# Batch 1's projections moved into the attention heads of batch 0, heads unrolled, three probability buffers

**Trace summary.** How to read it: one execution, slowest core, us unless ns; L and a number is a source line. 1 busy time by engine, 2 the same in 40 slices (tenths; PEclk the granted TensorE clock), 3 DMA queues, 4 the chain that set the end, 5 groups by cost and what they waited for, 6 DMA issues and landing times.

```text
span 1390.5 us, 23058 instructions
## 1 busy us (share of the span) xinstructions
PE 1205.7 (87%) x7776; PEld 371.6 (27%) x7776; DVE 643.7 (46%) x1148; ACT 1151.5 (83%) x1390; POOL 124.7 (9%) x140
## 2 busy tenths in 40 slices
PE   0897589999989999989999899999899999987795
PEld 0443222222211222212222112222122222445563
DVE  5663234433333344434333333444333333498988
ACT  3563269999998999989999989999999999557472
POOL 3232120000000000000000000000000002130113
PEclk9999899999999999999999999999999999989997
DMA  5122210000010100000000101000000000000003
GB/s 176 46 74 69 82 40 24 24 24 24 24 32 19 33 29 29 24 24 23 23 24 23 30 20 34 29 28 24 24 23 24 23 23 1 1 1 1 0 16 106
DMA packets 31186, 45.08 MB, mean 32 GB/s; under 512 B 4663, under 2 KB 22967, under 8 KB 31095
## 3 DMA queue, kind: packets, MB, share of 16 engines
q1 hardware_dynamic: 31095, 43.73, 10.6%
HBM read 31.00 MB, written 12.58 MB: 31 GB/s over the span
## 4 chain that ended last, share of the span: by engine, by line
ACT 34%; issue 29%; PE 19%; DVE 12%; ACTq 2%; SPq 2%; DMA 1%; POOL 1%; DVEq 0%; POOLq 0%
ACT work L533 31%; PE ps L1244 6%; PE ps L1233 4%; PE ps L1132 3%; PE ps L1125 3%; DVE stats L653 3%; DVE work L1018 1%; PE ps L1252 1%; DVE v_sb L979 1%; DVE y_sb L979 1%; ACTq L530 1%; DMA k_parts<-parts 1%; DVE y_sb L697 1%; PE ps L1118 1%; PE ps L1152 1%
## 5 line engine op out<-in xcount | busy, mean ns | idle before, releaser
L533 ACT ACTIVATE work<-ps 128x1024 f32<-128x1024 f32 x1024 | 973.8, 1021 | 54.2 <-PE ps L1233 44.9
L1244 PE MATMUL ps<-work,v_head 128*32 128x512 f32 x4096 | 552.7, 612 | 0.5 <-ACT work L533 0.5
L1233 PE MATMUL ps<-q_three,k_three 64*128 64x512 f16 x2048 | 400.2, 389 | 72.7 <-ACT work L533 40.9
L790 DVE TENSOR_REDUCE group_max<-ps 128x2 f32<-128x1024 f32 x248 | 303.8, 1225 | 204.1 <-PE ps L1182 204.1
L1233 PEld LDWEIGHTS ps<-q_three,k_three 64*128 64x128 f16 x2048 | 97.9, 92 | 651.1 <-ACT work L533 602.0
L889 DVE COPY square<-ps 128x512 f32<-128x512 f32 x32 | 22.1, 691 | 308.9 <-PE ps L1244 308.9
L1244 PEld LDWEIGHTS ps<-work,v_head 128*32 128x32 f32 x4096 | 80.9, 108 | 131.7 <-issue 126.9
L318 POOL TENSOR_TENSOR v_head<-v_sb,one_col 128x256 f32<-128x256 f32 x32 | 19.6, 612 | 929.2 <-PE ps L1244 929.2
L1182 PE MATMUL ps<-group_sums,q_three 48*128 48x512 f16 x496 | 95.0, 380 | 0.0
L1118 PE MATMUL ps<-ident_sb,token 128*128 128x128 f32 x192 | 29.1, 301 | 53.5 <-DVE token L751 38.1
L441 ACT ACTIVATE square<-work 120x512 f32<-120x512 f32 x32 | 20.1, 628 | 54.9 <-DVE work L759 54.8
(11 more groups left out here) (148 smaller groups left out, 834.1 us busy)
## 6 DMA issues: line engine op xcount, KB each, us to landing
k_three<-k_parts SPq DMA_DIRECT2D x64, 128.0 KB
q_three<-q_parts SPq DMA_DIRECT2D x64, 128.0 KB
x_sb<-in_x SPq DMA_DIRECT2D x8, 512.0 KB, 8.6
k_three<-k_parts SPq DMA_DIRECT2D x64, 64.0 KB
out<-y_sb SPq DMA_DIRECT2D x8, 512.0 KB, 2.9
q_parts<-parts SPq DMA_DIRECT2D x16, 240.0 KB, 2.4
k_parts<-parts SPq DMA_DIRECT2D x16, 240.0 KB, 2.4
k_three<-k_parts SPq DMA_DIRECT2D x64, 60.0 KB
```

Of the source, the lines that this page charges most:

```text
L533: nc.scalar.activation(probs[:, kb % 4, :].rearrange("p (f a q) -> p f a q", f=2, a=2)[:, :, half, :], ps[:, half * 2:half * 2 + 2, :], AC ...
L790: nc.vector.tensor_reduce(group_max[:, m % 2, :, pair], ps[:, 4:6, :], AX_X, ALU.max).then_inc(s_gmax, 1)
L1233: last = nc.tensor.matmul(ps[:, half * 2 + n, :], kT[m % 3][rows, kb * P:(kb + 1) * P], qT[m % 3][rows, half * CT:(half + 1) * CT], start= ...
L1244: last = nc.tensor.matmul(ps[c * VW:(c + 1) * VW, 6 + m % 2, :], v_head[:, m % 2, kb, :], probs[:, kb % 4, c * CT:(c + 1) * CT], start=(kb ...
```

**Starting point.**

| | us |
|---|---|
| median of 3 executions (1393.21 to 1393.75) | 1393.35 |
| the profiled execution's own time | 1392.25 |
| its span | 1390.5 |
| TensorE (PE) busy, 87% | 1205.7 |
| ScalarE (ACT) busy, 83% | 1151.5 |
| VectorE (DVE) busy, 46% | 643.7 |
| GpSimd (POOL) busy, 9% | 124.7 |
| exponentials, L533 on ScalarE, 1024 of them | 973.8 |

**Computes.**

```python
v = _log_map(mu, layernorm(x))
def proj_h(w):
    hh = w.reshape(B, T, h, dh)
    sp = jnp.clip(hh[..., 1:], -5.0, 5.0)
    x0 = jnp.sqrt(1.0 + jnp.sum(sp ** 2, axis=-1, keepdims=True) + EPS)
    return jnp.transpose(jnp.concatenate([x0, sp], axis=-1), (0, 2, 1, 3))
q = proj_h(v @ Wq.T)
k = proj_h(v @ Wk.T)
vv = jnp.transpose((v @ Wv.T).reshape(B, T, h, dh), (0, 2, 1, 3))
sc = (-q[..., :1] k[..., :1] + q[..., 1:] k[..., 1:]) / dh ** 0.5     # einsum, per head
at = jax.nn.softmax(sc, axis=-1)
out = jnp.einsum('bhqk,bhkc->bhqc', at, vv)
attn = _project(_exp_map(mu, out @ Wo.T))
x = x + layernorm(attn)
xr, xk = mu_r * x' + (1 - mu_r) * x'_prev, mu_k * x' + (1 - mu_k) * x'_prev    # x' = layernorm(x)
x = x + layernorm(sigmoid(xr @ W_r.T) * (relu(xk @ W_k.T) ** 2 @ W_v.T))
```

**Modification.** The first loop over chunks, on every engine, now ends after batch 0 (`range(BC)`). Chunk c of batch 1 is worked on inside heads 3(c-4) to 3(c-4)+2, in three parts: its transposes and two projections in the first head, two projections and half of the values in the second, the other values and the norms in the third. TensorE's pieces stand behind the key blocks 8 to 14. The copies, casts and the root that ScalarE does for a chunk of batch 0 go to VectorE (`late_turned`, `late_clip`, `late_values`, `late_root`, whose inverse root comes from a bit pattern and three Newton steps), the squares to GpSimd (`late_square`). The stores follow the loads of later heads. Head 0's maxima come after batch 0's last chunk instead of between chunks. The loops over heads become straight code on all engines. There are three probability buffers in place of four, and `oT`, which had two buffers in `square`, has one of its own. Norms have their two halves of 256 tokens on rows of their own, so that four products cover 128 rows.

```diff
+PROBS = 3
+CH = CT // 2
@@ memory
-        work = sb("work", [P, 4 * T])
+        work = sb("work", [P, PROBS * T + 16])
-        oT = square[:, 0:2, :]
+        oT = sb("oT", [P, CT])
@@ sync
-            with sp.Fori(1, H // 3) as i:
-                for n in range(3):
-                    refill(i * 3 + n, 0, n)
...
+            for g in range(3, HEADS):
+                place_shift(g - 2, (g - 2) % 3)
+                sp.wait_ge(s_scores, (g - 2) * 2 * KB)
+                if g == H:
+                    batch_stored(1)
+                load_head(g // H, g % H, g % 3)
+                stored_late(g - 3)
@@ gpsimd
+            for g in range(HEADS - 1):
+                after(pool, s_pv, g * KB)
...
+                load_v(g + 1, (g + 1) % 2)
+                c, part = BC + g // 3, g % 3
+                if c < CHUNKS and part < 2:
+                    for t in (2 * part, 2 * part + 1):
+                        low_part(c, t, square)
+                        late_square(c, t)
+                elif c < CHUNKS:
+                    low_part0(c)
@@ scalar
-            for c in range(CHUNKS):
+            for c in range(BC):
                 make_square(c, 0)
                 part0(c, 0)
...
-                        if not first or kb >= 4:
-                            act.wait_ge(s_pv, g * KB + (kb - 3))
+                        after(act, s_pv, g * KB + kb - PROBS + 1)
...
             exps(0, True)
-            with act.Fori(0, HEADS // 2 - 1) as i:
-                exps(i * 2 + 1, False)
-                exps(i * 2 + 2, False)
+            for g in range(1, HEADS - 1):
+                exps(g, False)
             exps(HEADS - 1, False, True)
@@ vector
+            def late_clip(c, t, bank):
+
+                dve.wait_ge(s_proj, c * 4 + t + 1)
+                dve.wait_ge(s_norms, c)
+                nc.vector.tensor_scalar(square[0:SR, t, :], ps[0:SR, bank, :], -5.0 * SCALE, 5.0 * SCALE,
+                                        ALU.max, ALU.min).then_inc(s_clipped, 1)
+                dve.wait_ge(s_clipped, c * 4 + t + 1)
+                dve.wait_ge(s_store[t], 16 * c)
+                nc.vector.tensor_copy(parts[0:SR, t, 0, :], square[0:SR, t, :]).then_inc(s_p0, 1)
...
+            def head(g):
+
+                c, part = BC + g // 3, g % 3
+                spare = 6 + (g + 1) % 2
+                late_chunk = c < CHUNKS
+                if g > 0:
+                    copy_out(g - 1)
                 for pair in range(PAIRS):
...
+                if late_chunk and part == 0:
+                    late_turned(c, 0, spare)
+                    late_turned(c, 1, 4).then_inc(s_vT, 1)
+                if late_chunk and part == 2:
+                    late_values(c, 1, spare)
+                set_shift(g + 1, 5)
+                if g + 2 < HEADS:
+                    sum_groups(g + 2)
+                if late_chunk and part == 0:
+                    late_clip(c, 0, 5)
+                    late_clip(c, 1, 4)
+                if late_chunk and part == 1:
+                    late_clip(c, 2, 4)
+                    late_clip(c, 3, 5)
+                    late_values(c, 0, spare)
+                if late_chunk and part == 2:
+                    if c + 2 < CHUNKS:
+                        to_token(c + 2)
+                    late_root(c, 4)
@@ tensor
+            def late_piece(g, kb):
+
+                c, part = BC + g // 3, g % 3
+                spare = 6 + (g + 1) % 2
+                if c >= CHUNKS:
+                    return
+                if part == 0:
+                    if kb == 8:
+                        pe.wait_ge(s_token, c + 1)
+                        after(pe, s_out, g)
+                        late_turn(c, 0, spare)
+                    if kb == 9:
+                        pe.wait_ge(s_gmax, (g + 2) * PAIRS)
+                        late_turn(c, 1, 4).then_inc(s_tr, 1)
+                    if kb == 11:
+                        pe.wait_ge(s_vT, c + 1)
+                        pe.wait_ge(s_shrow, g + 2)
+                    if kb in (11, 12):
+                        late_project(c, 0, kb - 11, 5)
+                    if kb in (13, 14):
+                        late_project(c, 1, kb - 13, 4)
+                if part == 1:
+                    if kb == 9:
+                        pe.wait_ge(s_gmax, (g + 2) * PAIRS)
+                    if kb in (9, 10):
+                        late_project(c, 2, kb - 9, 4)
+                    if kb == 11:
+                        pe.wait_ge(s_shrow, g + 2)
+                    if kb in (11, 12):
+                        late_project(c, 3, kb - 11, 5)
+                    if kb == 13:
+                        pe.wait_ge(s_out, g)
+                    if kb in (13, 14):
+                        ins = by_token(spare, kb - 13, vT[:, c % 2], w_sb["v"])
...
+                if part == 2:
+                    if kb == 8:
+                        pe.wait_ge(s_out, g)
+                    if kb in (8, 9):
+                        ins = by_token(spare, kb - 6, vT[:, c % 2], w_sb["v"])
...
+                    if kb == 11:
+                        pe.wait_ge(s_gmax, (g + 2) * PAIRS)
+                        pe.wait_ge(s_square, c * 4 + 4)
+                        norm_tile(0, 4)
+                    if kb == 12:
+                        norm_tile(1, 4).then_inc(s_norms, 1)
...
-            with pe.Fori(0, (HEADS - 2) // 6) as i:
-                for n in range(1, 7):
-                    head(i * 6 + n, n, False, False, i * (2 * 16 * LOADS_Q) + loads_of(n + 1, LOADS_Q))
+            scores(0, 0, 0)
+            for g in range(HEADS):
+                head(g)
```

More of the change, by code:

```diff
@@ L9 @@
 F16 = mybir.dt.float16
+I32 = mybir.dt.int32
 ACT = mybir.ActivationFunctionType
@@ L43 @@
 G_FIRST, G_TURN = 1, 10
+PROBS = 3
+CH = CT // 2
+ROOT_GUESS = float(0x5F3759DF)
+ROOT_STEPS = 3
 X1_POOL = 2
@@ L50 @@
     (3, 0), (3, 1)))}
[L52 to L55, removed]
 def sandwich(nc, x, wq, wk, wv, wo, wr, wkf, wvf, mus, ident, headsum, sign, diag, out):
@@ L90, in sandwich @@
         o_heads = y_sb[:, :, :].rearrange("p a b -> p (a b)").rearrange(by_head, g=HEADS, k=KB)
-        work = sb("work", [P, 4 * T])
+        work = sb("work", [P, PROBS * T + 16])
         clipped = work[:, 0:T].rearrange("p (t n) -> p t n", t=4)
[L95 to L98, removed]
+        root, dim0 = (work[:, T + 2 * n * CH:T + 2 * (n + 1) * CH].rearrange("p (b n) -> p b n", b=2) for n in range(2))
+        parts0 = work[:, T + 4 * CH:T + 4 * CH + PARTS * CH].bitcast(F16).rearrange("p (b s n) -> p b s n", b=2, s=PARTS)
+        probs = work[:, 0:PROBS * T].rearrange("p (n q) -> p n q", n=PROBS)
         xT = work[:, 0:2 * KT * (CT + 1)].rearrange("p (b k t) -> p b k t", b=2, k=KT)
@@ L204, in store0, with store @@
                 for n, dst in enumerate((q_parts, k_parts)):
-                    sp.dma_start(dst[b, :, DH - 1, :, cc * CT:(cc + 1) * CT].rearrange("s h t -> h s t"),
-                                 parts0[n * VW:n * VW + H, c % 2, :, :]).then_inc(s_store0[c % 2], 16)
+                    for half in range(2):
+                        first = cc * CT + half * CH
+                        sp.dma_start(dst[b, :, DH - 1, :, first:first + CH].rearrange("s h t -> h s t"),
+                                     parts0_of(c)[(2 * n + half) * VW:(2 * n + half) * VW + H, :, :]
+                                     ).then_inc(s_store0[c % 2], 16)
+            def store(c, t):
+                b, cc = c // BC, c % BC
+                rows = (q_parts, k_parts)[t // 2][b, :, :, :, :].rearrange("s i h t -> (i h) s t")
+                sp.wait_ge(s_p0, c * 4 + t + 1)
+                sp.wait_ge(s_p1, c * 4 + t + 1)
+                sp.dma_start(rows[(t % 2) * SR:(t % 2 + 1) * SR, :, cc * CT:(cc + 1) * CT],
+                             parts[0:SR, t, :, :]).then_inc(s_store[t], 16)
             def load_head(b, h, buf):
@@ L233, in batch_stored @@
                 for t in range(4):
-                    sp.wait_ge(s_store[t], 16 * (BC * (b + 1) + (b == 0 and t < 2)))
+                    sp.wait_ge(s_store[t], 16 * BC * (b + 1))
                 for n in range(2):
-                    sp.wait_ge(s_store0[n], 32 * BC // 2 * (b + 1))
-            for c in range(CHUNKS):
-                b, cc = c // BC, c % BC
+                    sp.wait_ge(s_store0[n], 64 * BC // 2 * (b + 1))
+            for c in range(BC):
                 for t in range(4):
[L242 to L246, removed]
+                    store(c, t)
@@ L247, in _ @@
                     if t == 1 and c > 0:
                         store0(c - 1)
[L249 to L253, removed]
-            place_shift(0, 0)
[L255 to L262, removed]
@@ L264, in _ @@
-            with sp.Fori(1, H // 3) as i:
-                for n in range(3):
-                    refill(i * 3 + n, 0, n)
[L267 to L273, removed]
+            store0(BC - 1)
+            batch_stored(0)
+            sp.wait_ge(s_memset, N_MEMSET)
@@ new lines, in _, with stored_late @@
```

(240 more changed lines are left out.)

122 lines of the change are left out of this document (69 added, 53 removed).

**Effect.** The kernel now needs 2.8% less time.

The changed kernel takes 1353.62 us (median of 4, 1352.59 to 1354.66), beside 1393.28 us for the kernel before in the same comparison: a ratio of 0.9716, 95% interval 0.9699 to 0.9733, 39.7 us less.

A forecast was written before the change was run, and what follows sets the result against it. The prediction took ScalarE to bound the kernel from head 0 on. Its terms, -42 for the earlier start, -20 for the turns and +35 for the pieces, summed to -27, so 1366 us, range 1346 to 1388.

The forecast's parts named there:

- The earlier start of head 0: Ahead of head 0: its shift row goes out at about 151 us instead of 192.85, 42 us less.
- The turns of TensorE's loop over six heads: Where TensorE's loop turns round, ScalarE idles 5.1 us in all; unrolling removes four such turns, an estimated 20 us.
- the head of 30.99 us: On ScalarE: a steady head is 32 exponentials back to back, 30.7 us, and then a gap of 0.29 us.
- The pieces inside the heads: TensorE's 16 pieces per chunk: most delay the next scores by 0.5 to 0.6 us, adding 35 us in four chunks.
- the price of a projection step: On TensorE: one step is 0.86 us, since four instructions are two steps and take 1.72 us.
- The slack of a key block: On TensorE, in each key block: the 0.27 us for which it waits for ScalarE.
- Three probability buffers: In the heads: should cost nothing, as the weighing three blocks back is issued before the current block's scores.
- room for the moved work: On VectorE and GpSimd: both have room for the work moved to them; no size was given.

**Why the time fell by 40 us where 27 were forecast.**

The main cause of the measured 39.7 us is the straight code of the heads. The kernel before with its loops over heads written out, and nothing else changed, took 1357.16 us beside 1392.19, 35.0 less. That batch 1's projections left the stretch ahead of the heads is nearly cancelled by what they cost inside them: 51.7 us against 46.7. The forecast had 42 and 35 for these two; that both were about 10 us too small, with opposite signs, was luck.

- **The earlier start of head 0, forecast at 42 us less, was 51.7 us less.** The mechanism was right: head 0's shift row, the input that its first scores wait for, had to wait for head 0's loads, for eight maxima and then for a place behind the other loads. Its size was off. The forecast let the row go out at about 151 us, where it had gone out at 192.85; it went out at 135.08, but took 9.22 us to land in place of 1.71. Of the 16 us that it was early, 6.5 are the loads, which began at 106.66 us instead of 113.2, now that none of batch 1's work stands between the last steps of batch 0; the rest is the loads and the maxima, which took less than the forecast had left for them.
- **The turns of TensorE's loop over six heads, forecast at 20 us, cost 18.6 us.** In the trace of before, ScalarE lost 5.5, 5.2, 5.2 and 2.6 us at the four turns, from the starts of its exponentials, and at each TensorE itself waited 3.2 to 3.7 us for nothing that the trace shows. After the first three of them the granted clock was 0.50, the lower level of 1.2 GHz, over the next 4 us, and the weighing of a block took 1.93 us instead of 1.06; after the fourth, with a wait of 3.2 us, it stayed at 1.00, the level of 2.4 GHz, and that turn cost the 2.6 us. With TensorE's loop alone written out the kernel took 1373.28 us, 18.9 less than 1392.19. What TensorE waited for was not shown: no run had a shorter loop on it. The trace of before has a transfer of 16 KB of instructions that starts 1.2 to 1.8 us after each of TensorE's four branches, and TensorE's matmuls resume 1.5 to 1.7 us after its end. The section "Instruction fetch mechanics" of the Trainium skill's page "Runtime: NRT & Kernel Launch" says that a taken branch to code outside the window that is held makes the engine fetch before it goes on. It gives room for 2048 instructions for TensorE and 512 for most others. By that, an estimate: six heads are 6 x 213 matmuls with as many weight loads, 2556 instructions, too many, while ScalarE's two heads are about 200. The traces agree with it: TensorE's turns show a gap, and ScalarE's turns, every two heads, none above 0.33 us.
- **ScalarE's loop was not in the forecast; it was worth 15.6 us.** This is the larger of two steps that failed: the forecast took the head of 30.99 us as the floor set by 32 exponentials and looked for a loop's price only at its turns. But 32 exponentials back to back took 30.66 to 30.74 us in the loop and 30.20 in straight code. In the trace of before, the 64 us from 630 us on hold 94 register operations on ScalarE beside 66 exponentials; in straight code there are none. With ScalarE's loop alone written out a head fell to 30.50 us and the kernel from 1392.19 to 1376.64 us. Whether the register arithmetic or the waits against registers take the time was not separated.
- **The pieces inside the heads, forecast at 35 us, cost 46.7 us.** The pieces are the 64 parts of batch 1's projections, turns and norms that TensorE does between key blocks. The other step that failed is the price of a projection step: 0.86 us was half of two steps standing back to back, but alone between 16-bit scores one took 1.05 us. The slack of a key block, in which TensorE waits for ScalarE, was forecast at 0.27 us and held: 1.91 less 0.99 for the weighing and twice 0.32 for the scores is 0.28. So a key block with such a step takes 2.68 us, and the step costs 0.77 us where 0.5 to 0.6 were put down, and all pieces together 0.73 on average. With 16 of the 64 pieces left out and all waits kept the changed kernel took about 14.3 us less, 1339.07 us: these are paid in TensorE's time, not in handshakes with other engines.
- **Three probability buffers, forecast to cost nothing, cost nothing that shows.** A steady head is 30.49 us with three and, in the kernel before with its loops written out, with four. In heads with pieces the two were not compared. VectorE and GpSimd had room for the moved work, as forecast: in heads 1 to 11 TensorE waited for neither.

The sum of the trace, from before to after, is -51.7 - 18.6 - 15.5 (0.50 us in each of 31 heads) + 46.7 = -39.1 us, by which the spans differ. With the errors of the start and the pieces nearly cancelled, what is left of the miss of 12.7 us is the loop on ScalarE, less some 3 us by which the other terms together came out worse than forecast.

**What to carry to other kernels.**

Price a loop in two places: at its turn, where the engine may stall (3.2 to 3.7 us here for six heads on TensorE, nothing above 0.33 us for two heads on ScalarE), and inside its body, by comparing the spacing of back-to-back instructions with straight code; an engine that seems to be at its floor may be at its loop's floor. Work that is moved into the slack of the bounding stage pays its price as a single piece in that place, less the slack of one block, so 64 pieces that overrun by 0.73 us on average give back 46.7 of the 51.7 us of an earlier start. When a change bundles a move with written-out loops, time the loops alone first.

**What the runs showed of the hardware that was not expected.**

A stall of TensorE of 3.2 to 3.7 us at a loop's turn cost ScalarE twice as much where the clock fell behind it. Four stretches of the trace of before (window, its length, busy time and count of PE, PEld, DVE, ACT and POOL, granted clock, DMA share, GB/s), behind the first three turns and around the fourth:

```profile
418.00:422.00 4.00, 4.00 (x22) 0.54 (x20) 0.69 (x1) 2.23 (x3) 0.61 (x1) 0.50 0.14 54
...
609.00:613.00 4.00, 4.00 (x18) 0.53 (x20) 0.69 (x1) 1.99 (x3) 0.61 (x1) 0.50 0.14 56
...
800.00:804.00 4.00, 3.89 (x18) 0.64 (x22) 0.69 (x1) 1.78 (x2) 0.61 (x1) 0.50 0.16 61
...
989.00:992.00 3.00, 0.97 (x10) 0.26 (x10) 0.00 (x0) 0.58 (x2) 0.00 (x0) 1.00 0.43 107
```

The clock is the third number from the end: 0.50 after the first three stalls, 1.00 at the fourth, where ScalarE lost 2.6 us and not 5. TensorE's scores (L1233) and weighing (L1244) behind the second and the fourth stall:

```profile
608.90 0.61 PE L1233 MATMUL ps<-q_three,k_three 64*128 64x512 f16 x2 [3.52 <-issue]
609.44 1.93 PE L1244 MATMUL ps<-work,v_head 128*32 128x512 f32 x8
...
991.03 0.39 PE L1233 MATMUL ps<-q_three,k_three 64*128 64x512 f16 x2 [3.21 <-issue]
991.35 1.06 PE L1244 MATMUL ps<-work,v_head 128*32 128x512 f32 x8
```

With ScalarE's loop alone written out it was the third turn, after a stall of 2.86 us, that left the clock at 1.00, and that turn cost 2.4 us, the others 4.4 to 5.6. No run changed the clock alone.

In ScalarE's loop, starts of successive exponentials lay about 920, 914, 920 and 1066 ns apart, again and again, in straight code 921, 913, 921 and 988: a loop in which nothing stalls visibly still took about 77 ns more in every fourth. And two projection steps took 1.72 us back to back ahead of the heads, while one step alone took 1.05 us among the scores.
